# Six in place of seven nodes per chunk of edges, in a graph and expert kernel on one core

## What was changed

One constant: the window of a chunk has six nodes in place of seven. Everything written with `WIN` follows it: the columns of `oh` and `cb` and of the products (112 to 96 and 56 to 48), the columns used of a PSUM bank (448 to 384), the elements of each addition (224 to 192), the pitch of a slot (135 to 134 columns), the fold, and the distance from which further rounds are run (7 to 6). The numbers of chunks, matmuls, additions and transfers, their order and their waits remain.

```diff
-WIN = 7
+WIN = 6
 W = -(-N // 8) * 8 + 8
 PITCH = 8
```

## What the kernel has to compute

```
x = x + L0_gnn(layernorm(x))
weight = einsum('rb,bio->rio', w_comp, bases)      # 32 relations, 8 bases of 512x512
h_rel  = einsum('ni,rio->rno', x, weight)
msg    = h_rel[etype, src] * norm                   # 41,250 edges
out    = segment_sum(msg, dst, num_segments=1250) + h_bias
```

## The kernel as it stood

| | before |
|---|---|
| median of 3 runs | 1132.03 us (1130.47 to 1135.6) |
| the profiled execution, its own time | 1133.85 us |
| its span, first to last instruction | 1132.3 us |
| mean granted TensorE clock | 0.958 |
| PE busy | 1006.7 us (89%) |
| DVE busy | 723.2 us (64%) |
| POOL busy | 405.8 us (36%) |
| moved by DMA | 213.49 MB, mean 189 GB/s |
| loop over chunks | first product at 48.9 us, last at about 564 us |

### One profiled run, no edit

One profiled execution on the slowest core, in us unless ns is written; L12 is line 12 of the kernel. 1 busy time (PEld: TensorE's weight loads), 2 busy tenths in 40 slices (PEclk: granted clock), 3 DMA queues, 4 the chain that ended last, 5 costly groups with the idle time before them and its releaser, 6 DMA issues.

```text
span 1132.3 us, 21749 instructions
## 1 busy us (share of the span) xinstructions
PE 1006.7 (89%) x8213; PEld 648.0 (57%) x8213; DVE 723.2 (64%) x1647; ACT 206.0 (18%) x304; POOL 405.8 (36%) x451
## 2 busy tenths in 40 slices
PE   1367899999999999999995699999995999997998
PEld 0356566666666666666545466656553444444887
DVE  8887677767676767767506899988535534202564
ACT  4710001101010101100004122222332111001431
POOL 2366575666656566656300533322105200000000
PEclk9987999999999999999995799999997999998999
DMA  8699888888788888888406355556536120003310
GB/s 217 236 370 395 278 276 274 270 272 289 252 261 275 257 273 283 271 274 265 148 19 191 110 165 173 178 174 189 170 101 190 56 75 0 1 0 101 120 56 37
DMA packets 74044, 213.49 MB, mean 189 GB/s; under 512 B 10838, under 2 KB 23666, under 8 KB 73950
## 3 DMA queue, kind: packets, MB, share of 16 engines
q0 software_dynamic: 31536, 143.41, 39.1%
q1 hardware_dynamic: 39405, 63.66, 17.4%
q10 hardware_dynamic: 3008, 5.13, 1.2%
HBM read 190.27 MB, written 21.89 MB: 187 GB/s over the span
## 4 chain that ended last, share of the span: by engine, by line
PE 68%; DMA 11%; issue 9%; DVE 7%; POOL 2%; DVEq 1%; ACT 1%; SPq 0%; ACTq 0%; POOLq 0%
PE ps L757 18%; DMA mid<-xs_d,src_i 9%; PE ps L737 9%; PE ps L994 8%; PE ps L900 5%; PE ps L887 5%; PE ps L1020 4%; PE ps L1035 4%; PE ps L963 3%; PE ps L970 3%; PE ps L740 2%; PE ps L739 2%; POOL mid L413 1%; PE ps L868 1%; DVE cnt L1560 1%
## 5 line engine op out<-in xcount | busy, mean ns | idle before, releaser
L413 POOL DMA_INDIRECT mid<-xs_d,src_i x324 | 318.4, 983 | 230.0 <-PE ps L740 129.8
L757 PE MATMUL ps<-big 128*128 128x512 f32 (+1 forms) x640 | 295.5, 606 | 1.7 <-DVE big L1230 1.7
L737 PE MATMUL ps<-cb,mid 128*128 128x112 bf16 x2592 | 220.2, 215 | 33.4 <-DMA mid<-xs_d,src_i 19.8
L1228 DVE TENSOR_TENSOR big<-ps,big 128x224 f32 x324 | 126.7, 391 | 133.5 <-PE ps L740 94.4
L737 PEld LDWEIGHTS ps<-cb,mid 128*128 128x128 bf16 x2592 | 165.8, 97 | 77.3 <-issue 43.1
L739 PE MATMUL ps<-cb,mid 128*128 128x56 bf16 x1296 | 207.1, 192 | 0.0
L740 PE MATMUL ps<-cb,mid 128*128 128x56 bf16 x1296 | 205.1, 189 | 0.0
L757 PEld LDWEIGHTS ps<-big 128*128 128x128 f32 (+1 forms) x640 | 115.0, 189 | 122.0 <-issue 120.1
L1230 DVE TENSOR_TENSOR big<-ps,big 128x224 f32 x324 | 127.0, 392 | 11.1
L740 PEld LDWEIGHTS ps<-cb,mid 128*128 128x128 bf16 x1296 | 129.8, 100 | 0.0
L739 PEld LDWEIGHTS ps<-cb,mid 128*128 128x128 bf16 x1296 | 128.7, 99 | 0.0
(11 more groups left out here) (223 smaller groups left out, 1066.5 us busy)
## 6 DMA issues: line engine op xcount, KB each, us to landing
mid<-in_f_w SPq DMA_DIRECT2D x48, 512.0 KB, 5.1
ye_d<-mid SPq DMA_DIRECT2D x16, 624.0 KB
big<-in_bases SPq DMA_DIRECT2D x8, 1024.0 KB, 12.9
mid<-xs_d,src_i POOLq DMA_INDIRECT x324
big<-et_d SPq DMA_DIRECT2D x12, 216.0 KB, 6.2
mid<-in_x SPq DMA_DIRECT2D x3, 768.0 KB, 10.0
big<-in_x SPq DMA_DIRECT2D x9, 256.0 KB, 5.8
x_d<-big ACTq DMA_DIRECT2D x9, 256.0 KB, 4.4
```

The source lines that it names most:

```text
L413: pool.indirect_dma_start(xg[:, j].rearrange("p s f -> p (s f)"), None, xs_d, bass.IndirectOffsetOnAxis(rows_of[:, j:j + 1], 0)).then_inc( ...
L737: MM(wide.rearrange("p (c m) -> p c m", c=2), xg[:, j, s, f * P:(f + 1) * P], cb[:, h, 0:2, j].rearrange("p c b w -> p c (b w)"), start=s ...
L757: ins = MM(bank[0:rows(t), :], slot3(t)[:, k * NBASE + base, 0:rows(t)], bases_s[base][:, k, :], start=base + k == 0, stop=base == NBASE - ...
L1228: V.tensor_tensor(a, both[:, 0], a, ALU.add).then_inc(S["half_done"], 1)
```

## On the chip

Change in run time: -0.83%.

The changed kernel takes 1123.51 us (median of 11 runs, 1119.18 to 1128.5) against 1133.07 us of the kernel before on the same chips (11 runs). The ratio is 0.9917, 95% interval 0.9897 to 0.9938: 9.4 us faster. On another chip later the ratio of the same two kernels was 0.9906 [0.9874, 0.9938]. The forecast was 11.5 us. The profiled execution of the changed kernel took 1126.65 us with a span of 1124.9 us.

A forecast was written before the change was run, and what follows sets the result against it. PE was taken to bound the loop's second part. Gains of 12.1 + 1.0 + 0.1 less 0.8 for waits and 0.9 for clock, 11.5 us, took the median from 1132.03 to 1120.5 us; range 1112 to 1126.

The forecast's parts named there:

- second part: Loop over chunks from 131 to 566 us, 276 chunks, taken to be bound by PE.
- first part: Chunk loop up to 131 us, 48 chunks, DMA 0.97 busy; 1.0 us of gain expected (0 to 1.5).
- The cadence: Inside a chunk on PE: groups of four matmuls every 135 to 137 ns in place of 150.
- the floor: PE's narrow matmuls take 25 to 27 ns however few their columns, so 56 to 48 columns gains nothing.
- every column counts: Rival, 13%: PE's 48-column matmuls shrink too, 80 ns per chunk; 17.8 us gained, 1114.
- paced by weight loads: Rival, 3%: weight loads or something else that is no column pace PE, so nothing is gained: 1132.
- Where it counts: Second part: 53.3 ns saved per chunk counts for 228 of 276 chunks, giving 12.1 us.
- new waits: PE's added waits for gathered rows in the second part: 0.8 us lost (0 to 6).
- a sign of being wrong: Named beforehand: PE's gather waits past 12 us, several stretches at half clock, or chunks still taking 0.6 us.
- the chain's discount: Second part: products hold 31.4% of the chain of waits, so 12.1 us counts of 14.7 at full weight.
- the gathers take it: Rival, 13%: half the stretches between tile products lose their gain to gathers; 6 us left, 1126.
- the clock turns it round: Rival, 4%: further half-clock windows in the second part cost 1.7 us each; 16 cost 27 us, giving 1147.

The follow-up runs named there:

- w5: Five nodes per chunk against seven in the kernel before, the sixth node's edges left out and further rounds kept off: 1115.59 us, ratio 0.9827.
- w8: Eight nodes per chunk against seven in the kernel before, matmuls of 128 and 64 columns: 1146.05 us, ratio 1.0100.
- two6: Six nodes, each gather fetching two of three row parts (2 KB in place of 3 KB), against the kernel before: 1101.56 us, ratio 0.9695.

## Review

### Why the prediction was right, and where it was off

The time, 1123.5 us, lies 3 us from 1120.5 and inside 1112 to 1126. The gain, 9.4 us, is 2 us under the forecast's. By the profiles the second part gives 8.7 us and the first -1.0; the 1.7 us between that and the 9.4 of the ratio lie within the scatter of what is behind the loop, where nothing was changed (564.8 to 571.8 us from the last chunk to the end). The total is nearer than its terms, and that is in part luck: the waits and the first part took more than was put on them, the columns gave a little more, and the scatter behind the loop gave some back. Point by point:

- **The cadence.** Right: 136 ns per group, the wide matmuls by their columns, the narrow ones on the floor. `w5` and `w8` show it on both sides. The rivals "every column counts" and "paced by weight loads" fall with it. But one of the two rows on which the floor was put was misread: the 54 matmuls at 38.91 us repeat steps of 26, 27 and 27 ns, 26.7 ns, which is 32 columns at 1.2 GHz. They lie behind an idle time of 27 us and ahead of the record of the clock, so their 26.8 ns is no floor at full clock. The 27 at 58.51 us, inside it at granted clock 1.00, step by 25 ns, and the floor rests on these.
- **Where it counts.** 276 chunks save 4 x 14 ns each, 15.5 us. The forecast let 12.1 us of 14.7 through by the chain, less 0.8 for new waits and 0.9 for the clock: 10.4 us in the second part. Measured: 8.7 us. The term mis-sized is the new waits: PE's waits for gathers grew from 5.1 and 9.2 us to 12.0, 12.1 and 12.8 us, past the 6 to 9 given. Waits over 12 us were named as a sign of being wrong, and this sign came. The growth is 5 us on the mean, where the chain's discount (2.6 us) and the 0.8 come to 3.4. The rival "the gathers take it" was the nearest one; `two6` shows what its mechanism was worth.
- **DVE.** Its lighter work was priced at 0.1 us since it lies beside PE's. That is probably too little: alone it was worth 2.2 and 5.8 us by the two ratios (0 to 9 by their intervals) and 3 to 5 us of the second part. Many of POOL's gathers are longer beside the coefficients' products, which would be a path from DVE to PE's waits that the chain doesn't show; this cause is argued, not shown. If it holds, it hid part of the mistake about the waits.
- **First part.** The sign was wrong: 1.0 us of gain was put there, and chunk 48 starts 1.0 us later on the mean, within the scatter of single profiles (128.6 to 133.6 us with seven nodes on PE). PE's time there was priced at constant clock. It got 47 to 56 us at half clock in place of 27 to 32; several stretches at half clock were a sign of being wrong too, and it came in this part, where the forecast did not look for it.
- **Clock in the second part.** With six nodes one, two and no stretches of 3.4 us at half clock in the three profiles, with seven one and none: under 1 us on the mean, as foreseen. The rival in which the clock turns it round is out.
- **Further rounds.** None ran: six nodes do for these inputs, and all counts of instructions are unchanged at 21749.

### What to carry to other kernels

Cut columns and price the cut by start-to-start steps, not by a matmul's own length, and look for a matmul of the same kind with fewer columns in the trace: it shows the floor below which nothing more comes. Where a ring of transfers has little slack, part of what a shorter burst of the busy engine saves goes into waits for it; count how long a buffer's loop (release, issue, landing) takes beside the burst. Look at where the record of the clock begins before a row is taken for full clock. And before a piece of work is called hidden, look at what runs beside it on the other engines: here POOL's gathers were shorter with DVE's lighter work, though nobody waited for DVE.

### What the runs showed of the hardware that was not expected

- A matmul of 96 columns taken as six out of every seven, in both its operand and its PSUM output, takes 48 to 53 ns; one of 112 contiguous columns takes 48 ns. A narrow one of 48 takes 34 or 28 ns against 27 and 25. At half clock a group of them takes 280 ns, as one of 336 contiguous columns, against 240.
- The first f32 matmul of 512 columns behind bf16 ones takes 83 ns longer to the next start (512 against 429 ns) than those that follow it.
- POOL's gather instruction takes 0.95 us at the median and up to 1.38 us beside DVE instructions with two SBUF inputs, though 36 of 65 beside L1218 took under 1 us.
- With less work per chunk at the same transfers, TensorE was at its lower clock for 47 to 56 us of the first part in place of 27 to 32 us, and its idle time there was the same, 22 to 24 us.
